# Making the low part of two weight blocks by ScalarE and an accumulating transfer

## The diff under test

For blocks 2 and 3, ScalarE writes the raw block twice: once as before into `w_hi`, once with scale -1 into `w_lo`, which is rounded in the same way. GpSimd then issues a transfer that adds the raw block onto `w_lo`. Blocks 0 and 1, and all blocks of the first step, keep the VectorE subtraction. TensorE and the raw loads wait for the transfer. Buffers get fixed addresses from 16512 on, and GpSimd's loops, and one turn of SyncE's, are written out.

```diff
+ADD_FROM = 2
+ARENA = 16512
...
-            return ctx.enter_context(nc.sbuf_tensor(name, [P, cols], dt))
+            free[0] += cols * 4
+            return nc.alloc_sbuf_tensor_at(name, [P, cols], dt, offset=free[0] - cols * 4)
...
-            def load_w(n, c, p, who):
-
-                sp.wait_ge(w_lo_ready, n - BLOCKS + 1)
+            def load_w(S, c, p, who):
+
+                before = S - 1
+                if c < ADD_FROM:
+                    sp.wait_ge(w_lo_ready, before * ADD_FROM + (BLOCKS - ADD_FROM + c + 1 if not (isinstance(before, int) and before == 0) else c + 1))
+                else:
+                    sp.wait_ge(w_lo_ready, c + 1)
+                    if not (isinstance(before, int) and before == 0):
+                        sp.wait_ge(w_added[c], before * 16)
...
                 copy(w_hi[c][:, :], w_raw[c][:, :]).then_inc(w_hi_ready, 1)
+                if c >= ADD_FROM:
+                    nc.scalar.activation(w_lo[c][:, :], w_raw[c][:, :], COPY, scale=-1.0).then_inc(w_neg_ready, 1)
...
+            def add_raw(n, c):
+
+                pool.wait_ge(w_neg_ready, n)
+                pool.dma_start(w_lo[c][:, :], w_raw[c][:, :], accum_op=ADD).then_inc(w_added[c], 16)
+
+            def step(b, p, prev, more):
+                S = b * PAIRS + p
+                start = isinstance(S, int) and S == 0
+                if not start:
+                    add_raw(S * 2, 3)
+                if prev:
+                    restore(b, p)
+                if more:
+                    add_raw(S * 2 + 1, 2)
...
             def split_w(n, c):
+                if c >= ADD_FROM:
+                    return
...
-                        pe.wait_ge(w_lo_ready, S * BLOCKS + c + 1)
+                        if c < ADD_FROM:
+                            pe.wait_ge(w_lo_ready, S * ADD_FROM + BLOCKS - ADD_FROM + c + 1)
+                        else:
+                            pe.wait_ge(w_added[c], S * 16)
```

More of the change, by code:

```diff
@@ L47, in low_rank_chain @@
     with ctx:
+        free = [ARENA]
         def sb(name, cols, dt):
-            return ctx.enter_context(nc.sbuf_tensor(name, [P, cols], dt))
+            free[0] += cols * 4
+            return nc.alloc_sbuf_tensor_at(name, [P, cols], dt, offset=free[0] - cols * 4)
         def ps(name):
@@ L81, in low_rank_chain @@
         w_hi_ready, w_lo_ready = sem("w_hi_ready"), sem("w_lo_ready")
+        w_neg_ready = sem("w_neg_ready")
+        w_added = [sem(f"w_added{c}") for c in range(BLOCKS)]
         blocks_done = sem("blocks_done")
@@ L171, in step @@
                 if not last or more:
-                    load_w(S * BLOCKS + 7, 3, 0 if last else p + 1, after if last else this)
+                    load_w(S + 1, 3, 0 if last else p + 1, after if last else this)
                 if not late or more:
-                    load_w(S * BLOCKS + 8, 0, p - (PAIRS - 2) if late else p + 2, after if late else this)
+                    load_w(S + 2, 0, p - (PAIRS - 2) if late else p + 2, after if late else this)
                     if last:
                         load_x(b + 1, 2)
-                    load_w(S * BLOCKS + 9, 1, p - (PAIRS - 2) if late else p + 2, after if late else this)
+                    load_w(S + 2, 1, p - (PAIRS - 2) if late else p + 2, after if late else this)
                     if last:
@@ L184, in step @@
                 if not late or more:
-                    load_w(S * BLOCKS + 10, 2, p - (PAIRS - 2) if late else p + 2, after if late else this)
+                    load_w(S + 2, 2, p - (PAIRS - 2) if late else p + 2, after if late else this)
                 if late and not last:
@@ L193, in row @@
                 this = adapter(b)
-                with sp.Fori(0, PAIRS // 2 - 1) as q:
+                step(b, 0, 0, prev, more, this, None)
+                step(b, 1, 1, prev, more, this, None)
+                with sp.Fori(1, PAIRS // 2 - 1) as q:
                     step(b, q * 2, 0, prev, more, this, None)
@@ L210, in _ @@
             for c in range(BLOCKS - 1):
-                load_w(BLOCKS + c, c, 1, first)
+                load_w(1, c, 1, first)
             all_rows(sp, row)
@@ L316, in _, with restore @@
         def _(pool):
-            def step(b, p):
+            def add_raw(n, c):
[10 more added lines that the diff above has]
+                    add_raw(S * 2 + 1, 2)
+            def restore(b, p):
                 for t in range(2):
@@ L322, in step, with row @@
                                             x_lo[:, tok(p * 2 + t)], ADD).then_inc(y_restored, 1)
-            def row(b):
-                pool.wait_ge(x_lo_ready, b * BLOCKS + 1)
+            def row(b, prev, more):
                 for p in range(2):
-                    step(b, p)
-                with pool.Fori(2, PAIRS) as p:
+                    pool.wait_ge(x_lo_ready, b * BLOCKS + 1)
+                    step(b, p, prev, True)
+                for p in range(2, PAIRS - 1):
                     pool.wait_ge(x_lo_ready, b * BLOCKS + BLOCKS)
-                    step(b, p)
+                    step(b, p, prev, True)
+                step(b, PAIRS - 1, prev, more)
             nc.gpsimd.iota(sel_at[:, :], pattern=[[1, P]], base=P, channel_multiplier=-1).then_inc(sel_placed, 1)
@@ L336, in _ @@
             pool.sem_inc(y_restored, TILES)
-            with pool.Fori(1, BATCH) as b:
-                row(b)
+            for b in range(BATCH):
+                row(b, b > 0, b < BATCH - 1)
             for n, tile in enumerate(range(TAIL_TURN - 1, TILES, TAIL_TURN)):
```

## What the kernel has to compute

```python
# x (8, 512, 2048), weight (8, 2048, 2048), B (8, 16, 2048), A (8, 2048, 16), ids (8,)
w = weight[ids]
x = x + einsum('bsi,boi->bso', x, w)
Bx = einsum('bni,bri->bnr', x, B[ids])
return x + einsum('bnr,bor->bno', Bx, A[ids])
```

## Where the time went without the edit

| | |
|---|---|
| time, median of 2 | 1486.05 us |
| the profiled execution: its time, its span | 1485.81 us, 1484.0 us |
| granted TensorE clock, mean | 0.996 |
| TensorE busy | 1462.6 us (99%) |
| VectorE busy | 635.0 us (43%) |
| ScalarE busy | 369.6 us (25%) |
| GpSimd busy | 156.0 us (11%) |
| the queue of SyncE's transfers | 210.79 MB, 41.5% of 16 engines' span |

### One profiled run, no edit

One profiled execution on the slowest core, in us unless ns is written; L12 is line 12 of the kernel. 1 busy time (PEld: TensorE's weight loads), 2 busy tenths in 40 slices (PEclk: granted clock), 3 DMA queues, 4 the chain that ended last, 5 costly groups with the idle time before them and its releaser, 6 DMA issues.

```text
span 1484.0 us, 18204 instructions
## 1 busy us (share of the span) xinstructions
PE 1462.6 (99%) x6544; PEld 1189.7 (80%) x6544; DVE 635.0 (43%) x647; ACT 369.6 (25%) x400; POOL 156.0 (11%) x122
## 2 busy tenths in 40 slices
PE   7999999999999999999999999999999999999996
PEld 6888878888788887888778887888878888788884
DVE  6222434336343363443633445434454334543344
ACT  5122321223221242122322123212241221421211
POOL 0000001101011011011110110101101101011012
PEclk9999999999999999999999999999999999999998
DMA  8222643337333383333723338333373334633334
GB/s 281 99 90 98 220 124 119 122 113 232 127 126 121 109 260 107 124 116 115 271 99 113 127 113 258 113 113 113 133 238 116 124 113 145 225 115 123 108 88 138
DMA packets 57359, 210.97 MB, mean 142 GB/s; under 512 B 7168, under 2 KB 10240, under 8 KB 52736
## 3 DMA queue, kind: packets, MB, share of 16 engines
q1 hardware_dynamic: 57344, 210.79, 41.5%
HBM read 177.21 MB, written 33.55 MB: 142 GB/s over the span
## 4 chain that ended last, share of the span: by engine, by line
PE 97%; DVE 1%; ACT 1%; POOL 0%; SPq 0%; DMA 0%; issue 0%; POOLq 0%
PE wx L527 93%; PE bx L477 2%; PE ta L495 2%; DVE w_lo L347 1%; ACT w_hi L227 1%; PE tsum L486 0%; POOL y L342 0%; DVE g_lo L347 0%; DMA w_raw<-wT 0%; SPq L134 0%; DVE t_parts L347 0%; POOLq L47 0%; PE ta L554 0%; DVE x_lo L347 0%; ACT x_hi L227 0%
## 5 line engine op out<-in xcount | busy, mean ns | idle before, releaser
L527 PE MATMUL wx<-x_hi,w_hi 128*128 128x512 f32 x2048 | 798.4, 390 | 7.8 <-DVE w_lo L347 7.8
L527 PE MATMUL wx<-x_lo,w_hi 128*128 128x512 f32 x2048 | 797.4, 389 | 0.0
L527 PE MATMUL wx<-x_hi,w_lo 128*128 128x512 f32 x2048 | 797.2, 389 | 0.0
L347 DVE TENSOR_TENSOR w_lo<-w_raw,w_hi 128x1024 fp32r<-128x1024 f32 (+1 forms) x268 | 357.5, 1334 | 551.8 <-ACT w_hi L227 551.8
L227 ACT ACTIVATE w_hi<-w_raw 128x1024 fp32r<-128x1024 f32 (+1 forms) x268 | 273.9, 1022 | 1052.3 <-PE wx L527 1052.0
L527 PEld LDWEIGHTS wx<-x_hi,w_hi 128*128 128x128 f32 x2048 | 384.8, 188 | 93.4 <-issue 13.7
L527 PEld LDWEIGHTS wx<-x_hi,w_lo 128*128 128x128 f32 x2048 | 384.8, 188 | 80.2
L527 PEld LDWEIGHTS wx<-x_lo,w_hi 128*128 128x128 f32 x2048 | 384.9, 188 | 79.6
L321 POOL TENSOR_TENSOR y<-x_hi,x_lo (+1 forms) x112 | 149.2, 1355 | 1308.9 <-DVE out_sb L387 1308.9
L364 DVE TENSOR_TENSOR y<-wx,y 128x512 f32 (+1 forms) x128 | 82.7, 686 | 130.0 <-PE wx L527 130.0
L387 DVE TENSOR_TENSOR out_sb<-ta,y 128x512 f32<-128x512 f32 x112 | 72.1, 686 | 119.1 <-PE ta L495 119.1
(11 more groups left out here) (26 smaller groups left out, 67.5 us busy)
## 6 DMA issues: line engine op xcount, KB each, us to landing
w_raw<-wT SPq DMA_DIRECT2D x252, 512.0 KB, 3.2
x_raw<-xT SPq DMA_DIRECT2D x28, 1024.0 KB, 7.0
outT<-out_sb SPq DMA_DIRECT2D x56, 512.0 KB, 2.6
a_raw<-aT SPq DMA_DIRECT2D x64, 128.0 KB, 6.5
y<-xT SPq DMA_DIRECT2D x16, 256.0 KB, 4.2
outT<-y SPq DMA_DIRECT2D x8, 512.0 KB, 3.8
w_raw<-wT SPq DMA_DIRECT2D x16, 128.0 KB, 4.7
b_raw<-bT SPq DMA_DIRECT2D x8, 128.0 KB, 3.4
```

The costliest lines, as they stand in the source:

```text
L347: return nc.vector.tensor_tensor(out, a, b, SUB)
L527: last = nc.tensor.matmul(wx[u][t][:, :], w[c][:, own], x[:, cols], start=k == 0 and n == 0, stop=k == CHUNKS - 1 and n == 2)
```

## Expected

The prediction took TensorE to bound the kernel; with nothing taken off the path and nothing put on it, perhaps a microsecond at the start or row borders, it forecast 1487 us, range 1483 to 1500 us.

## Timing with the edit

The edit cost 1.5% of the run time.

The changed kernel takes 1508.49 us (median of two runs, 1507.37 to 1509.62), a ratio of 1.0149 with a 95% interval of [1.0124, 1.0173]: 22 us slower, and above the range of the prediction. The span of the profiled execution grew by 23.7 us, to 1507.7 us.

A forecast was written before the change was run, and what follows sets the result against it.

The forecast's parts named there:

- TensorE bounds the kernel, and the freed VectorE time gains nothing: Whole run: removing about 126 VectorE subtractions, near 1.2 us each, gains nothing, since that engine isn't the limit.
- The chain of copy, add and landing fits between two uses of a block: Blocks 2 and 3: transfer estimated at 6 to 7 us, with 14 us available ordinarily, 10 us in a row's first step.
- The strongest way to a slower kernel: Accumulating transfer taking 15 us: ordinary steps lose 1 us, seven first steps 5 us each; about 1576 us; slower chance 0.09.
- Later reloads of the raw blocks have a step in hand too, and nothing is put on the path, but for perhaps a microsecond at the start or the row borders: Raw block reloads after the transfer: a step to spare, nothing added to the path except perhaps a microsecond at start or borders.

## Review

### Why the prediction was wrong

The forecast was 1487 us, with nothing added to the path; the changed kernel took 1508.49. The cause of the 22 us is that the next row's x comes late at the borders of rows, through the order of SyncE's queue. The first two loads of x stand there behind the reload of raw block 2, and that reload now waits for the accumulating transfer to have read the block; issued late, the loads then ran beside another such transfer and took longer. Putting just these x loads ahead of the reload, with every add left in place, brought the kernel from 1508.49 us to 1486.59, level with the 1486.59 of the kernel before on that chip. There the loads had more room than before the change: they were issued 4.6 us ahead of ScalarE's first copy of a row's last step, and not 0.9.

Point by point:

- *TensorE bounds the kernel, and the freed VectorE time gains nothing.* Right. VectorE's busy time fell from 635.0 to 439.2 us, 1.55 us for each of the 126 subtractions where 1.2 had been estimated, and with the x loads put ahead the time is that of before, not less.
- *The chain of copy, add and landing fits between two uses of a block.* Right. The add landed 4.8 us after issue in the median (an estimate of 6 to 7 had been made), and TensorE waited for none of the 126. Beside the loads of x one add took 11.4 us, more than the estimate; it still came in time.
- *The strongest way to a slower kernel is an add of 15 us that TensorE waits for.* Wrong in its path. The loss came without any wait of TensorE for a block of W.
- *Later reloads of the raw blocks have a step in hand too, and nothing is put on the path, but for perhaps a microsecond at the start or the row borders.* This step failed: the seven borders cost 22.4 us. It is true of the reloads, but SyncE issues in order, and what stands behind a reload had no step in hand. In the last step of a row the x load was issued at 537.71, 2.7 us behind ScalarE's first copy of that step (534.97); before, it was issued 0.9 us ahead of it (525.74 against 526.63). That is 3.6 us of waiting. Beside the add of block 3 the load then took 9.7 us; before, it had landed within 7.4. Together the split of x began 6 us later against TensorE's work.
- *What the lateness costs.* Some of it is free: the split of x may start 4.6 us behind the copy of block 0 before TensorE feels it, and before the change it started 1.0 us behind. So 3.6 us of the 6 cost nothing, and 2.4 us became a stall. The stall isn't even for x: ScalarE and VectorE work in order, and the small split of A, which TensorE needs in that step, stands behind the split of x. Taking the small split first, with x just as late, left 1490.36 us.
- *Neither part alone makes that stall.* With the adds kept and the x loads early, none; with the place in the queue kept and the add of block 3 held until x had landed, the wait for that split fell from 13.1 us to 0.6; with no add in the kernel and the x loads issued 4 us later than before, the time stayed at 1486.26 us, the load landing in 5.4 us. With the add held, the whole kernel stayed at 1503.04 us all the same: the next reload came later and the loads behind it closer together, A landed in 13.6 us against 7.7, and the waits for the low part of the product with B grew to 14.2 us. Late x with no add in the kernel at all, issued 9 us later than before, gave the same wait, 22.9 us over six borders, and 1522.59 us.

Of the 23.7 us by which the span grew, 15.4 are new waits of TensorE (13.1 for the split of A, 1.1 for y, 1.2 for the low part of the product with B). About 5 more are its clock: behind three of the six stalls the granted clock fell, and the matmuls started 0.43 us apart instead of 0.23 for some 3 to 4 us, which cost 1.6 us each time. The windows of the changed kernel behind the stall at 552 us show it (us, TensorE busy and matmuls, granted clock, share of the transfer engines, GB/s):

```profile
549.00:552.00 3.00, 0.90 (x4) 1.00 0.71 238
552.00:556.00 4.00, 3.71 (x11) 0.65 0.99 359
556.00:560.00 4.00, 4.00 (x18) 0.93 0.88 278
```

A mean of 0.65 is a mixture of the full and the half clock, 2.4 and 1.2 GHz. The Trainium skill's page "TensorE: Matmul & The Clock Gate", section "Part 1: The HAM clock gate", gives the clock two states, 1.2 GHz when idle and 2.4 GHz when busy; the spacing of 0.43 against 0.23 us agrees. Of the rest, 1.3 us was lost in the first 15 us of the run, where the matmuls stayed 0.43 us apart 2.4 us longer; the kernel before with x 9 us later, which has no add, lost as much there, so the change isn't needed for it. The last 2 us are what the six stalls cost beyond their listed waits, 0.3 us each also where the clock stayed full (a wait of 1.95 us cost 2.3).

### What to carry to other kernels

When a buffer comes free later, ask which queue waits for it and what else stands behind that wait; a reload with time to spare can hold up a load that has none. Look for such a load where the order of work changes, here at the border of two rows, since the ordinary step showed no trace of the loss. A stall names the tile that came last, and with in-order engines the late data may be that of the operation ahead of it.

### What the runs showed of the hardware

- An accumulating transfer of 512 KB within SBUF costs the transfer engines nearly twice what a plain transfer does: 126 of them took 23.2% of 16 engines' span, 2.8 us each, while 210.79 MB of plain transfers took 39.6%, 1.5 us per 512 KB. From issue to landing it took 4.8 us in the median and 11.4 us beside two loads of x.
- Stalls of 2.2 to 2.6 us cost 1.6 us more through the clock at three borders of six. A stall of 2.4 us left the clock full at one border and halved it at another, so these runs don't tell which stall will pay.
